# A fused transformer layer of one core: weights, maxima, mask and copies in another order

## The edit

The loads of the FFN base weights go ahead of those of the first condition weights, and the opening's lists of ScalarE, VectorE and TensorE follow this order; sixteen dummy products on an identity run first on TensorE. `project_q(0)` and `fuse(2)` wait for their weights slice by slice. In the rounds, the transpose of the maxima stands between the high and the low products of keys and values; the mask of the second half of the scores stands ahead of x1's transposes; ScalarE copies the values after the first exponentials, and x1 ahead of the queries; the rank part's first copy moves from ScalarE to VectorE. `project_out`, `project_kv` and `project_ffn` are cut into parts that are called one after the other. The diff, cut:

```diff
@@ -277,13 +277,13 @@
                 for src, at in ((router_t, 0), (experts_a_t, EXPERTS)):
                     sp.dma_start(stage_ffn[:, :, at:at + src.shape[1]], src.rearrange("(k p) n -> p k n", p=P)
                                  ).then_inc(ffn_in, 16)
+                for k in range(KT):
+                    sp.dma_start(stage_ffn[:, k, GATES:FFN], base_t[k * P:(k + 1) * P, :]).then_inc(base_in[k], 16)
                 sp.wait_ge(ids_in, 32)
                 n = sp.value_load(ids[0:1, 0:1], min_val=0, max_val=NCOND - 1)
                 for k in range(KT):
                     sp.dma_start(cond_raw[:, k:k + 1, :], cond_w_t[bass.ds(n, 1), k * P:(k + 1) * P, :]
                                  .rearrange("a p o -> p a o")).then_inc(cond_first_in[k], 16)
-                for k in range(KT):
-                    sp.dma_start(stage_ffn[:, k, GATES:FFN], base_t[k * P:(k + 1) * P, :]).then_inc(base_in[k], 16)
                 for k in range(KT):
                     sp.dma_start(stage_b[:, k * D:(k + 1) * D], w2[k * P:(k + 1) * P, :]).then_inc(w2_in[k], 16)
                 for k in range(KT):
...
@@ -462,6 +462,8 @@
 
             def split_a(b):
                 act.wait_ge(a_in, 16 * (b + 1))
+                if b > 0:
+                    act.wait_ge(low_done, b)
                 copy(lora_aw[:, :, 0:LOW_A, :], a_raw[:, :, :].unsqueeze(2).broadcast_to([P, KT, LOW_A, LR])
                      ).then_inc(a_hi, 1)
 
@@ -495,18 +497,22 @@
 
             def copy_v(f):
                 act.wait_ge(kv_done, f + 1)
+                if f > 1:
+                    act.wait_ge(rope_k, f + 1)
                 if f == 0:
                     act.wait_ge(zeroed, 9)
                 v = d_ps[:, KV:2 * KV].rearrange("s (j e d) -> s j e d", e=2, d=HD)
                 for e in range(2):
                     copy(v_ones[f % 2][e][:, :, 0, :], v[:, :, e, :]).then_inc(v_ready, 1)
 
-            def split_qk(f):
+            def split_k(f):
                 act.wait_ge(qkt_done, f + 1)
                 if f == 0:
                     act.wait_ge(owns_made, 3)
                 for e in range(2):
                     copy(k_pad[f % 2].hi[:, e, :], d_ps[:, SIDE], own_e[:, e:e + 1]).then_inc(k_hi, 1)
+
+            def split_q(f):
                 copy(flat(q_t[f % 2].hi), y_ps[:, :], SCORE_SCALE).then_inc(q_hi, 1)
 
             def exp_scores(t, e):
...
@@ -522,46 +528,44 @@
                 act.wait_ge(x1t_done, r + 1)
                 copy(flat(x1_t.hi), attn_ps(r)[:, :]).then_inc(x1t_hi, 1)
 
-            def split_low(r):
-                act.wait_ge(low_done, r + 1)
-                copy(low_t, d_ps[:, 0:P], LORA_SCALE).then_inc(low_hi, 1)
-
+            split_rank()
             split_xt(0)
-            split_rank()
+            for k in range(KT):
+                split_ffn(k)
             split_condition(0, range(KT))
-            split_ffn(0)
-            split_ffn(1)
-            split_ffn(2)
+            split_fused(0)
+            split_second(0)
+            split_second(1)
             copy_c(0)
-            split_ffn(3)
+            split_second(2)
+            split_second(3)
+            split_fused(1)
             split_c(0)
-            for k in range(KT):
-                split_second(k)
-            split_fused(0)
             split_qkv(0)
             split_qkv(1)
-            split_fused(1)
+            split_fused(2)
             split_qkv(2)
+            split_fused(3)
             split_qkv(3)
-            split_fused(2)
-            split_fused(3)
+            split_fused(4)
             split_condition(1, range(2))
             copy_v(0)
             split_condition(1, range(2, KT))
-            split_fused(4)
+            split_fused(5)
             split_xt(1)
-            split_fused(5)
-            split_qk(0)
             split_fused(6)
+            split_k(0)
+            split_q(0)
+            split_fused(7)
             copy_c(1)
-            split_fused(7)
             split_c(1)
             split_condition(2, range(KT))
             split_xt(2)
             copy_v(1)
             spread_maxima(0)
             exp_scores(0, 0)
-            split_qk(1)
+            split_k(1)
+            split_q(1)
             split_fused(8)
             exp_scores(0, 1)
             split_fused(9)
...
@@ -581,22 +585,21 @@
                 if prep:
                     split_condition(g, range(KT))
                     split_xt(g)
+                if batch(t):
+                    spread_maxima(t)
+                if batch(r):
+                    split_context(r)
+                if batch(t):
+                    exp_scores(t, 0)
                 if batch(f):
                     copy_v(f)
-                if batch(t):
-                    spread_maxima(t)
-                if batch(r):
-                    split_context(r)
-                if batch(t):
-                    exp_scores(t, 0)
-                if batch(f):
-                    split_qk(f)
+                    split_k(f)
                 if batch(r):
                     split_x1(r)
+                if batch(f):
+                    split_q(f)
                 if batch(t):
                     exp_scores(t, 1)
-                if batch(r):
-                    split_low(r)
                 if batch(t):
                     split_a(t)
             exp_top(LAST - 2)
...
@@ -748,7 +749,11 @@
                 rotate(f, y_ps, 0, D // HD).then_inc(rope_q, 1)
 
             def rotate_k(f):
-                dve.wait_ge(v_ready, 2 * (f + 1))
+
+                if f < 2:
+                    dve.wait_ge(v_ready, 2 * (f + 1))
+                else:
+                    dve.wait_ge(kv_done, f + 1)
                 if f == 0:
                     dve.wait_ge(sin_signed, 1)
                 else:
...
@@ -781,6 +786,8 @@
             def split_low(r):
 
                 rows = slice(LOW_X * LR, (LOW_X + 1) * LR)
+                dve.wait_ge(low_done, r + 1)
+                nc.vector.tensor_scalar(low_t, d_ps[:, 0:P], LORA_SCALE, None, ALU.mult).then_inc(low_hi, 1)
                 dve.wait_ge(low_hi, r + 1)
                 nc.vector.scalar_tensor_tensor(low_rest[rows, :], d_ps[rows, 0:P], LORA_SCALE, f32(low_t[rows, :]),
                                                ALU.mult, ALU.subtract).then_inc(low_rested, 1)
...
@@ -844,34 +851,34 @@
                                         ).then_inc(out_ready, 1)
 
             owns()
-            for k in range(KT):
-                split_condition(k)
             split_rank()
             for k in range(KT):
                 split_ffn(k)
-            split_c(0)
+            for k in range(KT):
+                split_condition(k)
+            split_fused(0)
             for k in range(KT):
                 split_second(k)
-            split_fused(0)
+            split_fused(1)
+            split_c(0)
             split_qkv(0)
             split_qkv(1)
-            split_fused(1)
+            split_fused(2)
             split_qkv(2)
+            split_fused(3)
             split_qkv(3)
             sign_sin()
-            split_fused(2)
-            split_fused(3)
+            split_fused(4)
             rotate_k(0)
             rotate_q(0)
-            split_fused(4)
             split_fused(5)
+            split_fused(6)
             split_k(0)
             split_q(0)
-            split_fused(6)
+            split_fused(7)
             dve.wait_ge(tables_made, 2)
             maxima(0, 0)
             maxima(0, 1)
-            split_fused(7)
             split_c(1)
             maxima(0, 2)
             maxima(0, 3)
...
@@ -971,8 +978,10 @@
 
         @block.tensor
         def _(pe):
-            def with_high(out, lhs, rhs, cols):
+            def with_high(out, lhs, rhs, cols, landed=None):
                 for k in range(KT):
+                    if landed is not None:
+                        pe.wait_ge(landed, k + 1)
                     nc.tensor.matmul(out, lhs.hi[:, k, :], rhs.hi[:, k, cols], start=(k == 0), stop=False)
                     nc.tensor.matmul(out, lhs.hi[:, k, :], rhs.lo[:, k, cols], start=False, stop=False)
 
...
@@ -1014,6 +1023,11 @@
                                     ).then_inc(max_t, 1)
 
             def score_t(t, e):
+                mask_t(t, e)
+                passes_t(t, e)
+                less_maxima(t, e)
+
+            def mask_t(t, e):
                 if e == 0:
                     pe.wait_ge(maxed, HEADS * (t + 1))
                     if t == 0:
...
@@ -1025,10 +1039,14 @@
                         nc.tensor.matmul(s_ps[j][tile_rows(b), :], ident_b[tile_rows(j), tile_rows(j)],
                                          later_b[tile_rows(j), b, :].unsqueeze(1).broadcast_to([TILE, PER, P]),
                                          start=True, stop=False)
+
+            def passes_t(t, e):
                 for key, query in passes(k_pad[t % 2], q_t[t % 2]):
                     for j in range(PAIRS):
```

(78 more changed lines are left out.)

## What the kernel has to compute

```python
c = einsum('bsi,boi->bso', x, weight[cond_ids])            # condition
q, k, v = c @ Wq, c @ Wk, c @ Wv                           # 32 heads of 16, 8 groups of keys
q, k = rope(q), rope(k)
x1 = x + (softmax(mask(q @ k.T) / 4) @ v) @ Wo
y = x1 @ W.T + ((x1 @ lora_A[lora_ids]) @ lora_B_w.T) * 0.5
base, logits = y @ W_base.T + b_base, y @ W_router.T
out = x1 + base + sum_over_top2(softmax(top2(logits)) * (y @ A_e.T) @ B_e) * 2
```

## The kernel as it stood

| what | value |
|---|---|
| time, median of 3 | 255.9 us (255.59 to 256.31) |
| the profiled execution's own time | 255.72 us |
| its span | 253.9 us |
| busy TensorE / VectorE / ScalarE / GpSimd | 90% / 72% / 46% / 34% |
| one round (stretch 106.50 to 132.66 us): busy TensorE / VectorE | 25.26 / 20.48 us |
| first product on TensorE | 9.45 us |

### One profiled run, no edit

How to read it: one execution, slowest core, us unless ns; L and a number is a source line. 1 busy time by engine, 2 the same in 40 slices (tenths; PEclk the granted TensorE clock), 3 DMA queues, 4 the chain that set the end, 5 groups by cost and what they waited for, 6 DMA issues and landing times.

```text
span 253.9 us, 5663 instructions
## 1 busy us (share of the span) xinstructions
PE 228.1 (90%) x1978; PEld 169.9 (67%) x1978; DVE 182.6 (72%) x915; ACT 117.3 (46%) x269; POOL 86.5 (34%) x93
## 2 busy tenths in 40 slices
PE   0588999989999999999999998999999998989894
PEld 0477977765667676777667766867775764656793
DVE  3499367638966896599749974988488947967753
ACT  3596436477374237514661566066602461054210
POOL 7200562359178006900490039202930140002020
PEclk9999999999999999999999999999999999999998
DMA  5999208015002401250116011601100120001111
GB/s 118 335 381 366 98 7 252 4 27 183 12 5 79 170 1 52 54 196 4 52 44 206 4 53 41 209 1 54 41 3 0 45 52 0 3 1 55 41 41 41
DMA packets 20047, 21.16 MB, mean 83 GB/s; under 512 B 6452, under 2 KB 11572, under 8 KB 20020
## 3 DMA queue, kind: packets, MB, share of 16 engines
q1 hardware_dynamic: 20020, 20.81, 25.3%
HBM read 18.71 MB, written 2.10 MB: 82 GB/s over the span
## 4 chain that ended last, share of the span: by engine, by line
PE 66%; DVE 16%; ACT 11%; issue 3%; DMA 1%; SPq 1%; POOL 1%; DVEq 0%
PE bank L976 10%; PE bank L981 9%; PE bank L977 9%; ACT stage_d L519 5%; PE bank L1055 5%; PE bank L1003 4%; PE bank L1069 3%; PE bank L987 3%; PE bank L1030 3%; DVE thrown L685 3%; PE bank L1071 3%; PE bank L1070 3%; ACT max_rows L419 2%; PE bank L1035 2%; DVE x L775 2%
## 5 line engine op out<-in xcount | busy, mean ns | idle before, releaser
L685 DVE CUSTOM_DVE_ANT_0 thrown<-bank,causal 128x128 f32<-128x128 f32 x256 | 56.1, 285 | 0.0
L374 POOL TENSOR_TENSOR rope_b<-rope_a,rope_b 128x128 f32<-128x128 f32 (+1 forms) x16 | 16.3, 1016 | 94.5 <-DVE rope_b L737 94.5
L354 POOL TENSOR_TENSOR cond_w_lo<-cond_raw,cond_w_hi 128x512 fp32r<-128x512 f32 x28 | 35.2, 1287 | 23.9 <-ACT cond_w_hi L419 23.9
L1069 PE MATMUL bank<-cond_w_hi,xt_hi 128*128 128x512 f32 x32 | 13.6, 425 | 9.4 <-DVE cond_w_lo L622 9.4
L976 PE MATMUL bank<-qkv_w_hi,c_t_hi 128*128 128x512 f32 (+1 forms) x64 | 21.4, 352 | 0.6 <-DVE c_t_lo L622 0.5
L685 DVE DVE_READ_ACCUMULATOR2_ANT neg_max<- 128x1 f32 x256 | 21.0, 82 | 0.0
L976 PE MATMUL bank<-fused_w_hi,late 128*128 128x324 f32 (+2 forms) x68 | 20.5, 316 | 0.0
L977 PE MATMUL bank<-qkv_w_lo,c_t_hi 128*128 128x512 f32 (+1 forms) x64 | 20.5, 337 | 0.0
L383 POOL TENSOR_TENSOR x_bias<-x,bias_row 128x512 f32<-128x512 f32 x8 | 10.2, 1277 | 29.9 <-DVE out_sb L843 28.8
L977 PE MATMUL bank<-fused_w_lo,late 128*128 128x324 f32 (+2 forms) x68 | 19.9, 306 | 0.0
L419 ACT ACTIVATE cond_w_hi<-cond_raw 128x512 fp32r<-128x512 f32 x32 | 17.9, 623 | 3.8 <-DMA cond_raw<-cond_w_t 3.8
(11 more groups left out here) (151 smaller groups left out, 619.6 us busy)
## 6 DMA issues: line engine op xcount, KB each, us to landing
cond_raw<-cond_w_t SPq DMA_DIRECT2D x7, 1024.0 KB, 5.6
xt_raw<-x_t SPq DMA_DIRECT2D x8, 256.0 KB, 5.9
x_nat<-x SPq DMA_DIRECT2D x8, 256.0 KB, 2.7
out<-out_sb SPq DMA_DIRECT2D x8, 256.0 KB, 2.0
cond_raw<-cond_w_t SPq DMA_DIRECT2D x4, 256.0 KB, 3.6
stage_d<-base_t SPq DMA_DIRECT2D x4, 256.0 KB, 5.8
stage_b<-w SPq DMA_DIRECT2D x4, 256.0 KB, 6.5
stage_a<-w_q SPq DMA_DIRECT2D x4, 256.0 KB, 6.5
```

Of the source, the lines that this page charges most:

```text
L354: pool.tensor_tensor(cond_w.lo[:, k, :], cond_raw[:, k, :], f32(cond_w.hi[:, k, :]), ALU.subtract).then_inc(cond_lo, 1)
L374: pool.tensor_tensor(qk[:, at:at + w], rope_a[:, at:at + w], rope_b[:, at:at + w], ALU.add).then_inc(qk_ready, 1)
L685: nc.vector.tensor_tensor_reduce(thrown[:, p % 2, j, e, :], s_ps[j][:, at:at + P], causal[:, :], -1.0, -MASKED, ALU.add, ALU.min, neg_max[ ...
L1069: nc.tensor.matmul(y_ps[:, :], xt.hi[:, k, :], cond_w.hi[:, k, :], start=(k == 0), stop=False)
```

## Forecast, written ahead of the run

It took VectorE's splits and the transfers ahead of them to bound the opening, TensorE with short waits on VectorE and ScalarE the rounds. Sum: 255.9 - 2.2 (opening) - 4.2 (rounds) = 249.5 us, range 246.0 to 253.5 us.

## Measured

Faster: a run takes 2.3% less time than it did.

The changed kernel takes 250.21 us (median of 4, 249.95 to 250.46), the kernel before beside it 256.11 us: a ratio of 0.9771 with a 95% interval of 0.9749 to 0.9792, or 5.9 us. The profiled execution took 250.14 us, with a span of 248.4 us against 253.9 us.

The account below looks back on a forecast made before the run.

Parts of the forecast that it names:

- The opening gains 2.2 us: Opening: reordered VectorE splits start the queries' product at most 1 us earlier, five instead of four fusing products done; 2.2 us.
- the dummies only part of a gain: Opening, TensorE: dummy products may spare part of the slow start, where a 512-column product took 0.43 instead of 0.23 us.
- The output product starts 0.6 us earlier: Rounds, TensorE: maxima's transpose 0.5 us earlier and values' copy (0.34 us) behind start the output product about 0.6 us earlier.
- GpSimd's sum: Rounds: the rotation's sum on GpSimd still ends at 126.0 us; the query transpose needs it, so most gain is lost.
- The mask ahead of x1's transposes fills VectorE's addition (0.4 us), and x1's copy ahead of the queries' brings the first rank product forward by 0.5 us: Rounds: mask on TensorE fills VectorE's 0.4 us addition; x1's copy ahead of the query's advances the rank product about 0.5 us.
- The wait for the rank copy is 0.45 us a round and goes: Rounds: the last rank product starts 0.45 us late, waiting for ScalarE busy with exponentials; VectorE's own copy removes that.
- Rounds: 0.7 us each, 4.2 us in all: Six rounds of 26.14 us each lose 0.7 us, 4.2 us in all; VectorE, full from gates to maxima, holds back the rest.
- the two items: Rounds: rank product about 0.5 us earlier by x1's copy order, and the 0.45 us wait for ScalarE's rank copy removed.
- the discount to 0.7 us: Rounds: only 0.7 us taken off each, as VectorE is full from the gates to the maxima.
- the first item: Rounds: x1's copy ahead of the query's brings the rank product forward by about 0.5 us.
- The tail gains nothing: Tail, after the rounds: no gain counted in the sum.
- The way to the other side: Condition's product 1 to 2 us later on the path, rounds VectorE-bound with 0.3 us more each: about 258 us; slower 0.09.

## Review

### Why the prediction was right, and which step of it failed

The forecast was 249.5 us; 250.21 us were measured. The main cause is in the rounds: the copy of the rank part had to wait on ScalarE behind four exponentials while VectorE stood idle for it (11.4 us in seven waits over the span). With this copy moved to VectorE on top of the new opening the kernel went from 254.01 to 251.31 us; with all else changed and the copy left on ScalarE it took 251.98 us instead of 250.21 us. The second cause is the new opening, 2.1 us alone (254.01 against 256.13 us). The third is the rounds' new orders, 2.0 us with the copy on ScalarE (254.01 to 251.98 us), 1.1 us with it on VectorE (251.31 to 250.21 us).

Starts within a round are counted below from VectorE's low part of the row maxima, and a round's last event is VectorE's copy of the gates, the router and expert columns of the FFN product, behind the last rank product.

- *The opening gains 2.2 us, by a queries' product up to 1 us earlier with one fusing product more done.* Right: 2.1 us measured with the opening alone, 0.91 us at the queries' product in the two traces. The rest, to 1.84 us at the second condition's low part (42.05 to 40.21 us), came where the eighth fusing product no longer stands between the second condition's product and its transposes. The forecast gave the dummies only part of a gain; without them the kernel took 250.96 us, 0.75 us more, but in the trace the second condition's low part was then only 0.08 us behind the latest of five kernels with the same opening and the dummies, so their share stays open.
- *The output product starts 0.6 us earlier, and most of the gain is lost at GpSimd's sum.* Right in kind, 0.47 us in size: the sum starts at 4.00 us before and 4.01 us after, and the transposes of keys and queries load their first weights at 5.72 us in both. What was left was 0.18 us at x1's addition, which does not need that sum (5.99 to 5.81 us).
- *The mask ahead of x1's transposes fills VectorE's addition (0.4 us), and x1's copy ahead of the queries' brings the first rank product forward by 0.5 us.* This step failed. The product came from 9.11 to 9.06 us. The gap that the mask was to fill was 0.24 us wide in the kernel before, the mask takes 0.37 us, and x1's addition is now earlier besides; so the mask holds x1's transposes back (6.73 us before, 6.79 us after). In the kernel with the mask behind x1's transposes, the other orders changed and the rank copy on ScalarE, the transposes start at 6.56 us and the first rank product at 8.83 us. The other orders thus brought about 0.3 us, and the mask's place took 0.23 us of it back. TensorE itself was ready earlier and waited for x1's low part instead (2.9 us in six waits, 1.3 us before).
- *The wait for the rank copy is 0.45 us a round and goes.* Right. The first to the last rank product took 2.79 us before (9.11 to 11.90 us) and 2.33 us after (9.06 to 11.39 us).
- *Rounds: 0.7 us each, 4.2 us in all, since VectorE holds back the rest.* Measured 3.9 us (0.57 us up to the first gates and 3.34 us in five rounds, 0.67 us in each). VectorE's stretch from the gates to the next maxima was 13.78 us before and 13.77 us after, as said. But the two items added up to about 0.95 us, and the discount to 0.7 us was put down to VectorE, while in truth the first item was nearly empty. In one round (maxima at 120.34 us before, 117.27 us after) the parts were 0.05 us, 0.46 us and 0.10 us, the last since the gates are copied 0.35 us after the start of their last product instead of 0.45 us, which no step had counted. One of the five rounds before was 0.2 us longer than the others from the maxima to the gates (12.56 against 12.36 us), and this excess is gone as well. That the sum came out near is in part luck: one error covered another.
- *The tail gains nothing.* It lost 0.25 us of span (42.60 to 42.85 us from the sixth gates to the end). With the copy on ScalarE it took 42.72 us, with the opening alone as well as with the opening and the orders (252.0 - 209.28 and 250.1 - 207.38 us); with the copy on VectorE and the old orders it took 42.90 us (249.4 - 206.50 us). So about 0.15 us goes with the copy on VectorE.
- *The way to the other side, the condition coming 1 to 2 us later on the path.* It did come 1.3 us later at its last product (13.88 to 15.22 us), and its result was split 2.3 us later (16.32 to 18.65 us). Yet the queries' product that needs it was 0.91 us earlier (24.32 to 23.41 us), as VectorE had done the weights' splits meanwhile, and in the rounds VectorE's added copy, 0.29 us long, fell where it had waited.

That the two parts of the rounds overlap is read from the traces. With the copy on ScalarE the path to the gates goes through the scores, the exponentials and the copy, and whatever brings the scores forward brings the gates forward: with the mask behind x1's transposes again, the exponentials waited 0.46 us for the scores, and five rounds took 129.75 us instead of 129.03 us (253.22 us instead of 251.98 us in all). With the copy on VectorE the path goes through x1, and the scores are off it. So the orders bring 0.37 us a round in the first case (130.90 to 129.03 us in five rounds) and 0.11 us in the second (128.12 to 127.55 us). In the second case the mask should rather stand behind x1's transposes, for up to 0.2 us a round by the 8.83 and 9.06 us above; this is an estimate, as no kernel had both.

### What to carry to other kernels

A short operation that is queued behind long ones on one engine's list can cost more than its length: here 0.31 us of copy cost 0.45 us a round by its place, and it went to an engine that stood idle waiting for it. Work put into a gap has to fit the gap: here a mask of 0.37 us went where 0.24 us had been free, and held back what stood behind it by 0.23 us. Before adding up several such steps, write down the chain of each as starts counted from one common event, since a step that only makes an engine ready earlier turns into a wait. Parts of a change that shorten two ways to the same event do not add: a square of four kernels shows how much they share.

### What the runs showed of the hardware

The granted clock of the opening does not tell how fast TensorE ran there. Busy times by stretch of the kernel before (stretch, its length, PE, PEld, DVE, ACT, POOL busy with instructions, granted clock, share of the DMA engines, GB/s):

```profile
9.00:11.00 2.00, 1.55 (x4) 1.29 (x5) 1.60 (x3) 0.83 (x2) 0.00 (x0) 1.00 0.96 335
11.00:13.00 2.00, 2.00 (x6) 1.52 (x5) 1.07 (x2) 1.66 (x3) 0.00 (x0) 1.00 1.02 380
```

The granted clock reads 1.00, and yet products of 512 columns start 0.43 us apart in these stretches, the lower level of 1.2 GHz; from 13.42 us on they start 0.23 us apart, near 2.4 GHz. With the dummies from 2.14 us on, the first products behind them, at 9.07 us, already ran at the higher level (324 columns 0.15 us apart, against 0.27 us without the dummies), and a gap of 0.9 us between the dummies' end and them did not lower it. The Trainium skill says in "TensorE: Matmul & The Clock Gate", Part 1, that "the default state is throttled, and activity releases the throttle". That part of the Trainium skill gives 426.7 and 215.7 ns from start to start for 512 columns at the two levels; the 0.43 us here agree, and the 0.23 us are a little above. That part of the Trainium skill also warns that the clock's events have been seen to be unreliable in trn2's records, and this case's row, 1.00 beside 0.43 us, fits that warning.

The first loads scatter: with the same opening, the first condition's product started on its last slice at 14.50, 14.80 and 15.11 us in three kernels, and 0.58 us of difference was left at the second condition's low part (39.98 to 40.56 us). A difference of some tenths in the opening needs more than one trace.
